# Half-group counting of scatters, output sums taken by ScalarE, and a last blanking shared by VectorE and GpSimd

### What is the reference?

```python
x_i, x_j = x[dst], x[src]                      # N = 50000 nodes, E = 25000 edges, D = 128, H = 4 heads
key = (x_i @ Wk + bk).reshape(-1, H, DH)
msg = (x_j @ Wm + bm).reshape(-1, H, DH)
query = (x_j @ Wq + bq).reshape(-1, H, DH) / sqrt(DH)
e = exp(scores - segment_max(scores, src)[src]);  scores = sum(query * key, axis=2)
alpha = e / segment_sum(e, src)[src] * count(src)[src]
out = segment_sum(msg * alpha, dst)            # dst arrives sorted, drawn as N * u**2
h = out @ W1 + b1
h = (h - mean(h, 0)) * rsqrt(var(h, 0) + eps) * gamma + beta      # over all nodes
y = layernorm(x + relu(h) @ W2 + b2)           # per node
```

### Which lines change?

Scatters are counted in half groups: tiles 6 to 3 of a group first, then tiles 2 to 0, with eight semaphores in place of four. `after(k)` gives a half group, worked out from the distribution of dst with four standard deviations to spare. The table `bound`, by which the kernel recognises a dst order that this doesn't fit, and the order of the first group's matmuls follow. The weigh of groups 0 to 26 is a plain product without an accumulated sum; the sum of h is taken in the blanking on VectorE (groups 0 to 5) and in ScalarE's copy (groups 6 to 26). Group 27 still sums in the weigh, and the carry into it is added apart. GpSimd begins its blanking at group 6 and not 7, and three row fetches are issued ahead of the split of the weights. In the last group VectorE blanks the first half of the columns and GpSimd the second. The diff is cut where semaphores and small tables follow from this.

```diff
@@ -42,7 +42,8 @@
 PLACE = 17
 SHADE = 24
 EXTRA = {8: 24, 11: 25, 14: 26, 17: 27}
-BLANK = 7
+BLANK = 6
+SOONER = 3
 SENT = 24
 WIDE = SORT + P
 ROOM = 8224
...
@@ -57,21 +58,32 @@
 DENSE_TURNS = len(TURNS)
 
 
-FIRST = [0, 1, 4]
+FIRST = [U - 1, U - 2, 2]
 DENSE_SLOTS = {0: 1, 1: 2}
 PICKS = [(g, c, k) for g in DENSE_SLOTS for c in range(DENSE_SLOTS[g]) for k in range(c, U)]
+HALVES = [list(range(U - 1, 2, -1)), list(range(2, -1, -1))]
+PARTS = 2 * GROUPS
+RING = 8
+
+
+def part_tiles(q, together):
+    g = GROUPS - 1 - q // 2
+    if together and g in DENSE_SLOTS:
+        return [] if q % 2 else list(range(DENSE_SLOTS[g]))
+    return HALVES[q % 2]
+
+
+def sent_to(q, together):
+    return 16 * sum(len(part_tiles(b, together)) for b in range(q % RING, q + 1, RING))
 
 
 def after(k):
-    return k - min(k // 3, 4) + (2 if k == DENSE_TURNS - 2 else 3 if k == DENSE_TURNS - 1 else 0)
-
-
-def sent(s, together):
-    return DENSE_SLOTS.get(GROUPS - 1 - s, U) if together else U
-
-
-def sent_to(s, together):
-    return 16 * sum(sent(b, together) for b in range(s % 4, s + 1, 4))
+    share = math.sqrt(TURNS[k][0] / N)
+    edges = E * (1 - share) + 4 * math.sqrt(E * share * (1 - share))
+    lowest = max(0, int((E - edges) // P)) if TURNS[k][0] else 0
+    g, tile = divmod(lowest, U)
+    q = 2 * (GROUPS - 1 - g) + (0 if tile in HALVES[0] else 1)
+    return q - 1 if g in DENSE_SLOTS and q % 2 else q
 
 
 def pieces(k):
...
@@ -82,8 +94,10 @@
     return sum(len(pieces(i)) for i in range(k))
 
 
-def open_below(g):
-    return min([TURNS[k][0] for k in range(DENSE_TURNS) if after(k) < GROUPS - 1 - g])
+def open_below(q):
+    if GROUPS - 1 - q // 2 in DENSE_SLOTS:
+        q -= q % 2
+    return min([N] + [TURNS[k][0] for k in range(DENSE_TURNS) if after(k) < q])
 
 
 def build(nc, x, src, dst, Wk, bk, Wm, bm, Wq, bq, W1, b1, gamma, beta, W2, b2, y):
...
@@ -225,7 +239,7 @@
 
         laid = PS[3][:, 0:H * TILES]
         turned_weights = [PS[n][0:96, 0:GW] for n in (0, 1, 3, 1)]
-        first_z = [(PS[0][:, 512:512 + D], 0, 1), (PS[1][:, 0:3 * D], 1, 4), (PS[1][:, 512:512 + 3 * D], 4, U)]
+        first_z = [(PS[0][:, 512:512 + D], U - 1, U), (PS[1][:, 0:3 * D], 3, U - 1), (PS[1][:, 512:512 + 3 * D], 0, 3)]
         cells = [PS[2][:, 0:512], PS[2][:, 512:1024], PS[3][:, 0:512], PS[3][:, 512:1024]]
 
         pace = {n: sem(f"pace_{n}") for n in ("pool", "act", "dve", "pe")}
...
@@ -465,23 +480,24 @@
             late = sp.value_load(late_i[0:1, 0:1], min_val=0, max_val=ROWS + 2)
 
             def load_z(s, last, together):
-                for b in range(max(0, last - 3), last + 1):
-                    sp.wait_ge(e_out[b % 4], sent_to(b, together))
+                for b in range(max(0, last - RING + 1), last + 1):
+                    if part_tiles(b, together):
+                        sp.wait_ge(e_out[b % RING], sent_to(b, together))
                 if s >= 4:
                     sp.wait_ge(z_moved, pieces_to(s - 3))
                 sp.dma_start(zin[s % 4][:, 0:TURNS[s][1] * D], turn_nodes(z_d, s)).then_inc(z_in[s % 4], 16)
 
             def work(together):
                 for s in range(DENSE_TURNS):
-                    load_z(s, after(s) if together else GROUPS - 1, together)
+                    load_z(s, after(s) if together else PARTS - 1, together)
                     if 5 <= s + 1 < DENSE_TURNS:
                         load_x(s + 1)
-                for s in range(GROUPS - 4, GROUPS):
-                    sp.wait_ge(e_out[s % 4], sent_to(s, together))
+                for q in range(PARTS - RING, PARTS):
+                    sp.wait_ge(e_out[q % RING], sent_to(q, together))
 
             with sp.If(late > 0):
-                for s in range(GROUPS - 4, GROUPS):
-                    sp.wait_ge(e_out[s % 4], sent_to(s, False))
+                for q in range(PARTS - RING, PARTS):
+                    sp.wait_ge(e_out[q % RING], sent_to(q, False))
                 work(False)
             with sp.Else():
                 work(True)
...
@@ -522,9 +538,9 @@
                         step(pool.memset(signs[32 * q:32 * q + 32, col:col + 1], -1.0))
                         step.settle()
             pool.sem_inc(consts, 1)
-            for g in range(GROUPS - 1):
-                step(pool.memset(bound[:, g * U:(g + 1) * U], float(open_below(g))))
-            step(pool.memset(bound[:, (GROUPS - 1) * U:TILES], float(N)))
+            for q in range(PARTS):
+                first = (GROUPS - 1 - q // 2) * U + HALVES[q % 2][-1]
+                step(pool.memset(bound[:, first:first + len(HALVES[q % 2])], float(open_below(q))))
             step(pool.memset(zring[:, 0:2, :], 0.0))
             step(pool.iota(seqno, [[1, SORT]], base=0, channel_multiplier=SORT))
             step(pool.iota(col_i[:, :], [[1, SORT]], base=0, channel_multiplier=0))
...
@@ -542,18 +558,18 @@
             def column(table, t):
                 return bass.IndirectOffsetOnAxis(ap=table[:, t:t + 1], axis=0)
 
-            def fetch(slot, table, t, done):
-                for k in range(U):
+            def fetch(slot, table, t, done, first=0, past=U):
+                for k in range(first, past):
                     pool.indirect_dma_start(out=rows[:, slot, k * D:(k + 1) * D], out_offset=None, in_=x[:, :],
                                             in_offset=column(table, t + k)).then_inc(done, 16)
 
-            def fetch_messages(g):
+            def fetch_messages(g, first=0):
                 last = slot_before(g)
                 if last is not None:
                     pool.wait_ge(m_turned, last + 1)
                 if g >= EARLY and slot_of(g) < 2:
                     pool.wait_ge(p_turned, BLOCKS)
-                fetch(slot_of(g), src_i, g * U, m_in[slot_of(g)])
+                fetch(slot_of(g), src_i, g * U, m_in[slot_of(g)], first)
 
             pool.wait_ge(indexed, 1)
             for g in range(EARLY):
...
@@ -612,13 +628,15 @@
             pool.sem_inc(a_all, 1)
             late = pool.value_load(late_i[0:1, 0:1], min_val=0, max_val=ROWS + 2)
 
+            pool.wait_ge(m_turned, slot_before(SHADE) + 1)
+            fetch(slot_of(SHADE), src_i, SHADE * U, m_in[slot_of(SHADE)], 0, SOONER)
             for n in range(1, 4):
                 pool.wait_ge(laid_added, n + 1)
                 split_weights(pool, step, whole, n)
                 pool.sem_inc(rest_split, 1)
 
             for g in range(SHADE, GROUPS - 1):
-                fetch_messages(g)
+                fetch_messages(g, SOONER if g == SHADE else 0)
             left = GROUPS - 1
             pool.wait_ge(m_turned, slot_before(left) + 1)
             pool.wait_ge(zeroed, 16 * CHUNKS)
...
@@ -627,7 +645,8 @@
                 pool.wait_ge(l_in[g % 4], ((g - BLANK) // 4 + 1) * 16)
                 if g >= BLANK + 2:
                     pool.wait_ge(h_made, g - 1)
-                pool.tensor_tensor(ended[:, g % 2, :], ringB[:, g % 2, :], last[g % 4][:, :],
+                own = slice(GW // 2, GW) if g == GROUPS - 1 else slice(0, GW)
+                pool.tensor_tensor(ended[:, g % 2, own], ringB[:, g % 2, own], last[g % 4][:, own],
                                    ALU.mult).then_inc(ended_made, 1)
                 k = g - BLANK
                 if k < U:
...
@@ -636,29 +655,32 @@
 
             pool.wait_ge(zeroed, 16 * CHUNKS)
 
-            def scatter(s, together):
+            def scatter(q, together):
+                s = q // 2
                 g = GROUPS - 1 - s
                 few = together and g in DENSE_SLOTS
-                if few:
-                    pool.wait_ge(z_dense, len(DENSE_SLOTS) - g)
-                elif s:
-                    pool.wait_ge(z_kept, s)
-                if s >= 4:
-                    pool.wait_ge(e_out[s % 4], (s // 4) * 16 * U)
-                for k in range(sent(s, together)):
+                tiles = part_tiles(q, together)
+                if tiles and q >= RING:
+                    pool.wait_ge(e_out[q % RING], sent_to(q - RING, together))
+                if tiles and q % 2 == 0:
+                    if few:
+                        pool.wait_ge(z_dense, len(DENSE_SLOTS) - g)
+                    elif s:
+                        pool.wait_ge(z_kept, s)
+                for k in tiles:
                     if s == 0 and k in FIRST:
                         pool.wait_ge(z_first, FIRST.index(k) + 1)
                     at = column(picked_i, g + k) if few else column(out_i, g * U + k)
                     pool.indirect_dma_start(out=z_d[:, :], out_offset=at, in_=group(big, g)[:, k * D:(k + 1) * D],
                                             in_offset=None, bounds_check=N - 1,
-                                            oob_is_err=False).then_inc(e_out[s % 4], 16)
+                                            oob_is_err=False).then_inc(e_out[q % RING], 16)
 
             with pool.If(late > 0):
-                for s in range(GROUPS):
-                    scatter(s, False)
```

(52 more changed lines are left out.)

### What does the profiler show before the change?

The page is one execution under the profiler, slowest core; times in us unless marked ns, Lnnn a source line. Parts: engine busy times, 40 slices in busy tenths (PEclk is TensorE's granted clock), DMA queues, the critical chain, the costliest instruction groups (busy, mean ns, idle before and its releaser), DMA issues. The chain is left out here.

```text
span 854.4 us, 8211 instructions
## 1 busy us (share of the span) xinstructions
PE 580.9 (68%) x2105; PEld 339.4 (40%) x2105; DVE 598.1 (70%) x1762; ACT 288.0 (34%) x510; POOL 603.5 (71%) x652
## 2 busy tenths in 40 slices
PE   1556456454676886675999468875788787787983
PEld 1222222232353553342444324433545445454741
DVE  5999999966101011058798698894379999999977
ACT  0121221201111101112100225664446667667545
POOL 7777777776677776776677567554677777777770
PEclk9975555556666557667899888997889998989885
DMA  2444445323111112135500436544389999999964
GB/s 63 163 145 168 139 139 177 130 93 130 43 53 53 52 53 52 46 95 179 218 2 2 114 101 192 178 117 143 124 284 352 397 376 367 372 383 370 365 244 178
DMA packets 47477, 146.38 MB, mean 171 GB/s; under 512 B 16991, under 2 KB 24748, under 8 KB 47420
## 3 DMA queue, kind: packets, MB, share of 16 engines
q1 hardware_dynamic: 21912, 67.74, 23.1%
q10 hardware_dynamic: 7748, 47.81, 14.1%
q0 software_dynamic: 17760, 30.20, 12.3%
HBM read 84.73 MB, written 64.14 MB: 174 GB/s over the span
## 5 line engine op out<-in xcount | busy, mean ns | idle before, releaser
L547 POOL DMA_INDIRECT rows<-in_x,src_i x189 | 191.3, 1012 | 59.3 <-issue 57.0
L652 POOL DMA_INDIRECT z_d<-big,out_i x182 | 178.9, 983 | 65.1 <-issue 54.2
L547 POOL DMA_INDIRECT rows<-in_x,pair_i x126 | 120.5, 957 | 47.7 <-issue 43.3
L1616 PE MATMUL ps<-ident,rows 128*128 128x128 f32 x322 | 67.4, 373 | 93.7 <-DMA rows<-in_x,src_i 52.8
L1616 PEld LDWEIGHTS ps<-ident,rows 128*128 128x128 f32 x322 | 52.3, 191 | 135.3 <-DMA rows<-in_x,src_i 71.7
L799 ACT ACTIVATE room<-room,lnsm 128x128 f32<-128x128 f32 x208 | 82.4, 481 | 2.2 <-DVE lnsm L1581 2.2
L1420 DVE SCALAR_TENSOR_TENSOR ringB<-ps,bkc,zring 128x896 f32<-128x896 f32 x12 | 13.8, 1151 | 82.4 <-PE ps L1612 82.4
L1611 PE MATMUL ps<-ringA,wm 128*128 128x512 f32 x56 | 52.4, 1034 | 23.7 <-ACT ringA L675 21.2
L1548 DVE BATCH_NORM_STATS2 lnst<-room 128x6 f32<-128x128 f32 x322 | 64.6, 278 | 0.8
L1573 DVE TENSOR_TENSOR room<-room,ps 128x512 f32<-128x512 f32 (+1 forms) x92 | 51.3, 611 | 19.4 <-PE ps L1894 19.4
L1881 PE MATMUL ps<-w,ringA 128*128 128x128 f32 x378 | 61.8, 313 | 0.0
(11 more groups left out here) (390 smaller groups left out, 1163.3 us busy)
## 6 DMA issues: line engine op xcount, KB each, us to landing
z_d<-zring ACTq DMA_DIRECT2D x24, 896.0 KB, 3.8
room<-in_x SPq DMA_DIRECT2D x22, 896.0 KB, 6.8
y<-room ACTq DMA_DIRECT2D x22, 896.0 KB, 9.6
rows<-z_d SPq DMA_DIRECT2D x14, 896.0 KB, 8.7
ringB<-z_d SPq DMA_DIRECT2D x7, 896.0 KB
zring<-z_d SPq DMA_DIRECT2D x6, 896.0 KB
room<-last_d SPq DMA_DIRECT2D x21, 224.0 KB, 3.3
zring<-in_x SPq DMA_DIRECT2D x5, 896.0 KB, 7.6
```

The costliest lines, as they stand in the source:

```text
L547: pool.indirect_dma_start(out=rows[:, slot, k * D:(k + 1) * D], out_offset=None, in_=x[:, :], in_offset=column(table, t + k)).then_inc(don ...
L652: pool.indirect_dma_start(out=z_d[:, :], out_offset=at, in_=group(big, g)[:, k * D:(k + 1) * D], in_offset=None, bounds_check=N - 1, oob_i ...
L1616: last = pe.transpose(out[:, k * P:(k + 1) * P], data[:, k * P:(k + 1) * P], ident[:, :])
```

### How fast was the old version?

| what | value |
|---|---|
| time, median of 3 (range) | 859.2 us (858.9 to 860.29) |
| the profiled execution's own time | 856.23 us |
| its span in the profile | 854.4 us |
| VectorE busy | 598.1 us (70%) |
| GpSimd busy | 603.5 us (71%) |
| TensorE busy, granted clock | 580.9 us (68%), 0.772 |
| ScalarE busy | 288.0 us (34%) |
| first weigh to end of last scan on VectorE | 479.57 to 581.81 us |
| first scatter, last scatter (issue on GpSimd) | 591.2 and 830.7 us |
| four adds of a turn (L1573), back to back, in the chain that ended last | 2.13 us |
| VectorE waiting for L1894 (z moved into PSUM) before an add to `room` | 19.4 us, 8 times, longest 12.2 |
| DMA busy share, 634 to 700 and 700 to 798 us | 0.98 and 1.00, at 370 and 374 GB/s |

### Did it help?

The edit saved 0.82% of the run time.

The changed kernel takes 852.5 us (median of 6, 850.38 to 854.65), the kernel before 859.75 us in the same series (856.64 to 861.86). The ratio is 0.9918 with a 95% interval of 0.9894 to 0.9942: 7.0 us less, between 5.0 and 9.1. The forecast was 10.9 us less, 848.4 us, in a range of 844.5 to 853; the measured median lies near the slow end of that range. The profiled execution took 852.71 us with a span of 850.9 us.

A forecast was written before the change was run, and what follows sets the result against it. The prediction took VectorE to bound both changed stages, the segment sums and the turns. Gains of 3 us (segment sums), 0.9 us (last blanking) and 7 us (first turns) made 10.9 us, about 848.4 us, range 844.5 to 853.

The forecast's parts named there:

- The forecast of this step: First turns: sooner loads of z for turns 1 and 2 bring turn 2's statistics from 634.4 to 627.4, 7.0 us less.
- that the tail takes nothing back: Last turns: the scatters move up only by the segment sums' 4 us, yet turn 27's load still just fits.
- turn 27's load come just in time: Tail: load issued near 823.5 instead of 831.3, landing six us later; VectorE wants it at about 830.
- three scatters fewer: Tail: turn 27's load needs three scatters fewer, so it is issued near 823.5 us instead of 831.3.
- The segment sums: 3 us forecast: Segment sums on VectorE: 3 us gained in all, as TensorE also sets the pace around groups 8 to 18.
- 27 accumulator reads of 0.14 us: Segment sums: 27 weighs lose their accumulator read on VectorE, 0.14 us each, 3.8 us gained.
- The six sums added to the blankings: Segment sums: six sums added to VectorE's remaining blankings cost 0.8 us.
- One blanking fewer on VectorE: Segment sums: VectorE does one blanking fewer, which gives about 1.1 us.
- The last blanking: 0.9 us forecast: Last group: its blanking, 1.88 us on GpSimd with everything waiting, is halved, 0.9 us gained.
- The rival that the DMA queues set the pace: From 634 us on: full DMA queues set the pace, sooner loads only queue longer; some 861 us; slower overall 0.03.

### Why was the prediction right in direction and range, and 4 us too large?

In the last stage GpSimd scatters tiles of edge results into the node array z in DRAM, while VectorE works through 29 turns of nodes, each on a part of z that is loaded back once enough scatters have landed. "Statistics" are the first step of a turn behind the adds of z, and "first scatter" is where this stage's clock starts in each trace.

**The main cause.** The kernel became faster mainly because the loads of z for turns 1 and 2 wait for fewer scatters, so VectorE starts its uninterrupted run of turns sooner. The new counting and its new `after`, put alone on the kernel before, take it from 858.87 to 854.57 us. The full change with the old waits for turns 0 to 26 takes 857.9 us, when the full change takes 852.5. From the first scatter to the statistics of turn 3 VectorE needs 51.5 us before, 44.7 us after, 44.3 us with the new counting alone and 51.4 us with the old waits. The forecast of this step was 7.0 us on VectorE's path, and this pair of traces has 6.8. Other executions differ: the three traces with the old waits have 51.5, 51.4 and 49.7 us, the five with the new ones 44.1 to 46.4, so the mean difference is 6.1 us.

Not all of this is the finer count. Worked out from the code, turn 1 waits for 11 tiles in place of 14, which takes half groups; turn 2 waits for 14 in place of 21, and 14 tiles are two whole groups. Its gain comes from the tighter bound in the new `after` and would have been open to the old count. No run separates the two.

**The step that failed: that the tail takes nothing back.** The prediction had turn 27's load come just in time. In the changed kernel it is issued 233.5 us after the first scatter, but VectorE is ready for it at 834.1 us and gets its first piece at 836.45; it waits 3.4 us in all, and 4.2 us with the new counting alone. In these traces a scatter is issued every 1.28 us on GpSimd, however far VectorE has come. Counted from the first scatter, the load moved up by 6.5 us and VectorE's readiness for its data by 10.7 us (250.0 to 239.3). The load did better than forecast: three scatters fewer are 3.8 us, and from the issue of the last scatter that it needs to the load itself it takes 2.3 us where it took 4.4. Two things weren't in the sum. After 7.2 us without work TensorE moves the first pieces in 2.07 us instead of 1.02; before the change too it took 2.08, but it was done 3.9 us ahead of VectorE. And VectorE came sooner than was reckoned: the statistics of turns 3 and 26 are 192.7 us apart before and 188.7 us after, since TensorE packed the last two groups at a granted clock of 1.00 (2.4 GHz) from 806 to 818 us, where the kernel before had 0.63 from 804 to 818 us. The prediction took VectorE's pace from that one slower trace. In the times the new counting gave 4.3 us (2.7 to 5.9) and not 7.0.

How much of the missing part the wait for turn 27 takes in a median execution stays open. With seven scatters in the middle left out the wait was gone from the trace, yet the time fell from 852.5 to 851.2 us only, and the intervals allow for no change as well as for the whole 3.4 us. With turn 27 waiting for three more tiles the time was 853.5 us, 1 us more, and not the 3.8 us of three scatters. In the two traces of the new counting where TensorE's clock falls in the packing (192.9 and 194.4 us between the statistics of turns 3 and 26), VectorE loses its time there and then finds turn 27's data ready. The end is the later of two paths, and which one it is differs between executions.

**The segment sums: 3 us forecast, 2.4 us found in this pair of traces, by other terms.** In each of the 28 groups VectorE weighs the messages (a product) and scans them, and in the first ones it blanks rows as well. From the third weigh to the end of the last scan it takes 94.83 us before and 92.44 after. The other traces with the old sums have 93.85 and 95.62 us, the five with the new sums 92.44 to 92.55.
- 27 accumulator reads of 0.14 us were to give 3.8 us. They gave 0.05 us a group where VectorE doesn't wait (16 groups here, 0.9 us): the scan waits for its weigh to finish anyway, and starts 1.16 us after it instead of 1.22.
- Between its waits for TensorE, from the 13th group to the 22nd, a shorter group gave nothing: three groups take 10.77 us after and 10.67 before, and the time off the product comes back as a longer wait (start, us, and idle time in brackets; two lines of the kernel before, then two of the changed one):

```profile
537.92 1.09 DVE L1459 SCALAR_TENSOR_TENSOR ps<-big,ps 128x896 f32<-128x896 f32 x1 [0.91 <-PE ps L1791]
548.60 1.10 DVE L1459 SCALAR_TENSOR_TENSOR ps<-big,ps 128x896 f32<-128x896 f32 x1 [0.91 <-PE ps L1791]
542.08 1.10 DVE L1484 TENSOR_TENSOR ps<-big,ps 128x896 f32<-128x896 f32 x1 [1.18 <-PE ps L1828]
552.84 1.09 DVE L1484 TENSOR_TENSOR ps<-big,ps 128x896 f32<-128x896 f32 x1 [1.17 <-PE ps L1828]
```

- VectorE waits so four times. The first of these waits was 2.03 us before and 1.21 after, 0.8 us less. With the old sums it was 1.03 us in another trace, so this part may be chance.
- The six sums added to the blankings were to cost 0.8 us. They cost nothing: blanking and next weigh begin 0.99 us apart with and without them.
- One blanking fewer on VectorE gave 1.0 us, about as forecast.
- The first two groups stand outside this count. From the first weigh to the end of the last scan it takes 102.2 us before and 102.8 after, as TensorE's clock came back later ahead of the changed kernel's first blanking.

**The last blanking: 0.9 us forecast, 0.4 us found.** From the end of the last scan to the first scatter it takes 9.41 us before and 9.00 us after. VectorE's half took 0.62 us, but GpSimd's half took 1.47 us, where half of the old 1.88 is 0.94. A fixed cost of an instruction explains little of it: GpSimd's f32 products of 224 columns in the kernel before take 0.61 us where nothing disturbs them, and a straight line from there to 1.88 us at 896 columns gives 1.03 us at 448, an estimate. The missing 0.44 to 0.53 us is nearly the time of VectorE's half, which runs at that moment. The Trainium skill, page "SBUF — State Buffer", section "SBUF: two separate sides", says that a VectorE product with both inputs in SBUF and a GpSimd instruction that reads SBUF block each other by an exclusive lock. By that rule the trace agrees, with 1.47 us in all five traces that have the split; no run has a half on GpSimd with VectorE idle.

**The sum.** 4.3 us of counting, 2.4 us of segment sums and 0.4 us of blanking make 7.1 us; measured are 7.0 us (5.0 to 9.1). That they meet is partly luck: the first is a difference of times, the others are read from one pair of traces. In the times the segment sums and the blanking are smaller. With the new sums and the old waits the kernel took 857.9 us, 0.7 us less than before (between 2.7 less and 1.2 more), and with the new counting alone it took 854.57 us, 2.0 us more than the full change without early fetches beside it (852.62). By the first of these counting is worth some 5 us on top of the new sums, not 4.3. The rival that the DMA queues set the pace fell: with the DMA engines busy at 1.01 and 1.00 from 640 to 760 us, VectorE still keeps 8.1 to 8.4 us a turn and waits for no loaded data between turn 0 and turn 27.

### What carries over to other kernels?

When a consumer waits for a producer's blocks, look first at the turns in which it still waits: a finer count or a tighter bound there moves the whole run behind it. Then follow the producer's own pace to the last turn, since what the consumer gains it may wait for there. And price a removed instruction by when the next one can start (weigh to scan: 1.22 to 1.16 us), not by its own duration (0.14 us), and at nothing where another engine sets the period (three groups: 10.67 to 10.77 us).

### What was not expected of the hardware?

- The stretch from first to third weigh, the start of the segment sums, takes 7.4 us in some executions and 9.7 to 10.4 us in others, with or without the changed sums and fetches. Row fetches issued early on GpSimd were suspected and cleared: without them, put back behind the split of the weights, the stretch is 9.7 us. At 7.4 us the granted clock of TensorE is back at 1.00 (2.4 GHz) by 488 us at the latest; at 9.7 us and more it is still 0.50 (1.2 GHz) from 484 to 488 us. The engine had been idle for 6.4 us (before) and 8.2 us (after) ahead of the stretch. The Trainium skill, page "TensorE: Matmul & The Clock Gate", section "What's actually happening", says that the point at which the clock rises varies between executions of one kernel; the traces agree, with 2.3 us and more at stake.
- In the packing of the last two groups TensorE ran at 1.00 in some executions and at about 0.5 at first in others (0.50 from 800 to 806 us with the early fetches put back). VectorE's stretch from turn 3 to turn 26 was 188.7 to 189.1 us in three traces and 192.6 to 194.4 us in five.
- The sum added to a blanking on VectorE (its accumulator read lasts 0.08 us) didn't delay the next instruction at all.
